# Filling the empty expert slots place by place from another queue, and scoring the first chunk ahead of the bias transpose

## What was changed

The eight fills of one expert each become five fills of one place each: fill `j` writes places `128 j` to `128 j + 127` of all eight experts, from SyncE's queue between the loads of `x`. Tile `t` of the stage can reach no place past `128 (t + 1) - 1`, so the scatters of the first choice of tiles 0 to 4 each wait for one fill. The writes to the spare rows go to SyncE's queue too. The router's weights and the bias are loaded ahead of the second chunk of `x`. TensorE turns and scores the first chunk before it turns the bias, and ScalarE copies them in that order.

```diff
-        slots_ready = sem("slots_ready")
+        filled = [sem(f"filled{j}") for j in range(SLOT_TILES)]
+        meta_ready = sem("meta_ready")
...
+            def fill(sp, j):
+                if j == 0:
+                    sp.wait_ge(empty_made, 1)
+                places = slots[0:SLOTS, :].rearrange("(e j p) d -> j p e d", e=NE, p=P)
+                sp.dma_start(places[j], empty[:, j:j + 1, :].to_broadcast([P, NE, ROW])).then_inc(filled[j], 16)
+
+            def fill_spare(sp):
+                for m in range(2):
+                    sp.dma_start(resid[m][N:N + CAP, :].rearrange("(p j) d -> p j d", p=P), empty[:, :, 0:D]).then_inc(spare_ready, 16)
...
             def tensor(pe):
-                pe.wait_ge(consts, 1)
-                pe.wait_ge(first_loaded, 48)
                 nc.tensor.transpose(start.bank, b1_nat[:], ident[0:NE * KF, 0:NE * KF]).then_inc(b1_turned, 1)
                 pe.wait_ge(b1_out, 1)
 
             def scalar(act):
-                act.wait_ge(empty_made, 1)
-                for e in range(NE):
-                    act.dma_start(slots[e * CAP:(e + 1) * CAP, :].rearrange("(p j) d -> p j d", p=P), empty[:]).then_inc(slots_ready, 16)
-                for m in range(2):
-                    act.dma_start(resid[m][N:N + CAP, :].rearrange("(p j) d -> p j d", p=P), empty[:, :, 0:D]).then_inc(spare_ready, 16)
                 act.wait_ge(b1_turned, 1)
                 nc.scalar.activation(b1T[:], start.bank, ACT.Copy).then_inc(b1_out, 1)
...
                         load(0, 0, 0)
+                        start.sync(sp)
                         load(1, 1, 0)
-                        start.sync(sp)
-                        with sp.Fori(1, NCH // 2) as i:
+                        start.fill(sp, 0)
+                        load(2, 0, 1)
+                        for j in (1, 2, 3):
+                            start.fill(sp, j)
+                        load(3, 1, 1)
+                        start.fill(sp, 4)
+                        for i in range(2, NCH // 2):
                             for q in range(2):
                                 load(2 * i + q, q, i)
+                        start.fill_spare(sp)
                         tables.sync(sp)
...
                         else:
+                            pe.wait_ge(consts, 1)
+                        norm_turn(pe, nb, 0, 0)
+                        if not project:
+                            pe.wait_ge(start.first_loaded, 48)
+                        score(0, 0)
+                        if not project:
                             start.tensor(pe)
-                        norm_turn(pe, nb, 0, 0)
-                        score(0, 0)
...
                     def head():
+                        evacuate(0, 0)
                         if not project:
                             start.scalar(act)
-                        evacuate(0, 0)
...
                             for j in range(CT):
+                                if m == 0 and c < 2 and k == 0 and c * CT + j < SLOT_TILES:
+                                    pool.wait_ge(filled[c * CT + j], 16)
                                 nc.gpsimd.indirect_dma_start(
...
-                        pool.wait_ge(slots_ready, 16 * NE * (m + 1))
+                        if m == 1:
+                            pool.wait_ge(meta_ready, 16 * NE)
```

More of the change, by code:

```diff
@@ L230, in scalar @@
             def scalar(act):
-                act.wait_ge(empty_made, 1)
-                for e in range(NE):
-                    act.dma_start(slots[e * CAP:(e + 1) * CAP, :].rearrange("(p j) d -> p j d", p=P), empty[:]).then_inc(slots_ready, 16)
-                for m in range(2):
-                    act.dma_start(resid[m][N:N + CAP, :].rearrange("(p j) d -> p j d", p=P), empty[:, :, 0:D]).then_inc(spare_ready, 16)
                 act.wait_ge(b1_turned, 1)
                 nc.scalar.activation(b1T[:], start.bank, ACT.Copy).then_inc(b1_out, 1)
-            start.sync, start.gpsimd, start.tensor, start.scalar = sync, gpsimd, tensor, scalar
+            start.sync, start.fill, start.fill_spare = sync, fill, fill_spare
+            start.gpsimd, start.tensor, start.scalar = gpsimd, tensor, scalar
             return start
@@ L1254, in body @@
                                 sp.dma_start(slots[e * CAP:(e + 1) * CAP, D:D + 2].rearrange("(p j) d -> p j d", p=P),
-                                             meta[:]).then_inc(slots_ready, 16)
+                                             meta[:]).then_inc(meta_ready, 16)
                         elif r % 2 == 0 and not (isinstance(x, int) and x == 0) and exists(x + 2):
```

## The program it belongs to

```python
def _L0_ffn_ref(x, w_router, b_router, w1, b1, w2, b2):
    # n = 4096 tokens, e = 8 experts, TOP_K = 2
    logits = xf.astype(jnp.float32) @ w_router + b_router
    gates = jax.nn.softmax(logits, axis=-1)
    topv, topi = jax.lax.top_k(gates, TOP_K)
    cap = max(1, int(CAP_FACTOR * n / e))                    # 640
...
    pos = jnp.cumsum(onehot, axis=0)[jnp.arange(n * TOP_K), e_flat] - 1
    keep = pos < cap
    posc = jnp.minimum(pos, cap - 1)
    buf = jnp.zeros((e, cap, d), x.dtype).at[e_flat, posc].add(jnp.where(keep[:, None], xf[tok], 0.0))
    h = jax.nn.gelu(jnp.einsum('ecd,edf->ecf', buf, w1) + b1[:, None, :], approximate=False)
    out = jnp.einsum('ecf,efd->ecd', h, w2) + b2[:, None, :]
...
x = x + 0.5 * _L0_ffn_ref(_layernorm(x, axis=-1), ...)
x = x + _L0_attn_ref(_layernorm(x, axis=-1), ...)
x = x + 0.5 * _L0_ffn_ref(_layernorm(x, axis=-1), ...)
```

## The kernel as it stood

| | us |
|---|---|
| time before, median of 3 (range) | 2341.17 (2340.52 to 2343.87) |
| the profiled execution, its own time | 2338.97 |
| its span in the profile | 2337.1 |
| busy TensorE matmul / VectorE / ScalarE / GpSimd | 2088.2 / 1940.8 / 1324.1 / 547.9 |

### Profiler output for the unedited kernel

One profiled execution on the slowest core, in us unless ns is written; L12 is line 12 of the kernel. 1 busy time (PEld: TensorE's weight loads), 2 busy tenths in 40 slices (PEclk: granted clock), 3 DMA queues, 4 the chain that ended last, 5 costly groups with the idle time before them and its releaser, 6 DMA issues. The chain is left out here.

```text
span 2337.1 us, 41805 instructions
## 1 busy us (share of the span) xinstructions
PE 2088.2 (89%) x16881; PEld 1172.9 (50%) x16881; DVE 1940.8 (83%) x3710; ACT 1324.1 (57%) x1453; POOL 547.9 (23%) x596
## 2 busy tenths in 40 slices
PE   4569996968999999999999999999999985639998
PEld 3469995533333333333333333333333334539998
DVE  5657774968999999999999999999999916737775
ACT  2323331210777777777777777777777781223332
POOL 5745554861000000000000000000000003635554
PEclk9979998985999999999999999999999997769999
DMA  7624445343000000010010000000001013514442
GB/s 252 221 64 122 120 120 128 135 158 89 6 33 21 23 34 28 16 35 33 9 38 33 13 31 33 24 19 33 30 14 39 9 42 119 174 65 113 112 110 56
DMA packets 99299, 161.01 MB, mean 69 GB/s; under 512 B 15524, under 2 KB 70116, under 8 KB 95972
## 3 DMA queue, kind: packets, MB, share of 16 engines
q1 hardware_dynamic: 78980, 124.35, 15.9%
q0 software_dynamic: 17664, 27.41, 6.0%
q10 hardware_dynamic: 2464, 6.60, 0.7%
HBM read 94.15 MB, written 67.85 MB: 69 GB/s over the span
## 5 line engine op out<-in xcount | busy, mean ns | idle before, releaser
L1387 DVE TENSOR_REDUCE mx<-pM 128x1 f32<-128x512 f32 x2032 | 1275.1, 683 | 43.8 <-PE pM L981 43.1
L1374 ACT ACTIVATE big<-pS 128x1024 f32<-128x1024 f32 x1024 | 1048.9, 1025 | 330.6 <-PE pS L1306 323.3
L1322 PE MATMUL pOv<-big,vh 128*32 128x256 f32 x8192 | 658.4, 393 | 15.8 <-ACT oe L1364 13.0
L981 PE MATMUL pM<-hk,hq 48*128 48x512 f32 x2032 | 590.4, 510 | 11.5 <-DVE mx L1387 3.5
L981 PEld LDWEIGHTS pM<-hk,hq 48*128 48x128 f32 x2032 | 237.8, 187 | 463.3 <-DVE mx L1387 442.0
L1306 PE MATMUL pS<-hq,hk 50*128 50x512 f32 x2048 | 459.7, 404 | 2.3 <-DMA hq<-mt 2.3
L1322 PEld LDWEIGHTS pOv<-big,vh 128*32 128x32 f32 x8192 | 162.7, 108 | 391.8 <-issue 212.2
L1442 POOL CAST mp<-mx 128x16 fp32r<-128x16 f32 x32 | 6.3, 197 | 1296.1 <-DVE mx L1395 1296.1
L871 ACT ACTIVATE hfe<-pHe,b1ce 128x640 f32<-128x640 f32 x128 | 101.9, 796 | 268.3 <-issue 195.7
L1306 PEld LDWEIGHTS pS<-hq,hk 50*128 50x128 f32 x2048 | 224.4, 188 | 19.7 <-issue 19.3
L596 POOL DMA_INDIRECT slots<-rowsr,destr x128 | 128.3, 1002 | 49.1 <-issue 37.6
(11 more groups left out here) (160 smaller groups left out, 2675.8 us busy)
## 6 DMA issues: line engine op xcount, KB each, us to landing
W<-L_ffn_w SPq DMA_DIRECT2D x32, 1024.0 KB, 8.4
XEe<-slots SPq DMA_DIRECT2D x16, 645.0 KB, 4.4
qk_parts<-spl SPq DMA_DIRECT2D x16, 512.0 KB, 2.8
qk_parts<-W SPq DMA_DIRECT2D x16, 512.0 KB, 2.8
hq<-qk_parts SPq DMA_DIRECT2D x32, 256.0 KB
hk<-qk_parts SPq DMA_DIRECT2D x32, 256.0 KB
attn<-oe SPq DMA_DIRECT2D x64, 128.0 KB
slots<-empty ACTq DMA_DIRECT2D x8, 645.0 KB, 10.8
```

The lines of the kernel that those rows point to most:

```text
L981: return nc.tensor.matmul(bank, q[r:r + QROWS, t * P:(t + 1) * P], k[r:r + QROWS, j * CHUNK:(j + 1) * CHUNK], start=True, stop=True)
L1322: ins = nc.tensor.matmul(pO[32 * j:32 * (j + 1), cols], vh[r // 2][:, u, e, :], pt[u % RING][:, g, e, cols], start=(u == 0 and part == 0), ...
L1374: nc.scalar.activation(pt[u % RING][:, g], pS[:, g], ACT.Exp, scale=DH ** -0.5).then_inc(exped, 1)
L1387: nc.vector.tensor_reduce(out=mx4[q][:, s:s + 1], in_=pM[:, bank[s], :], axis=AX.X, op=ALU.max).then_inc(m_reduced, 1)
```

## A guess before measuring

GpSimd's 64 scatters were taken to bound the first 120 us. 5.35 - 1.28 = 4.1 us, plus 0.3, summed to 4.4 us off 2341.17: 2336.8 us, range 2334.0 to 2340.2.

## On the chip

Run time stayed within half a per cent, down by 0.25%.

| | before | after |
|---|---|---|
| median of 20 executions each, side by side, us | 2342.07 (2337.06 to 2346.69) | 2336.94 (2327.53 to 2343.91) |
| ratio, 95% interval | | 0.9975 [0.9965, 0.9985] |
| span of the profiled execution, us | 2337.1 | 2325.7 |
| mean granted clock of that execution | 0.945 | 0.948 |

The kernel is 0.25% faster, 3.5 to 8.2 us by the interval (0.0015 and 0.0035 of 2342). The two profiled executions differ by 11.4 us, about twice the 5.1 us between the medians, so the spans must not be subtracted and called the gain. The profile after is of the fastest of its 20 executions.

The account below looks back on a forecast made before the run.

Parts of the forecast that it names:

- saving of 4.4 us: Whole kernel: 4.1 us net from the first chunk's chain plus 0.3 us from the load of `x`, off 2341.17 us.
- GpSimd's 64 scatters set the end, and the stage shifts as the first of them does: First 120 us: scatters run from 30.39 to 119.10 us; the stage ends earlier by as much as the first scatter starts earlier.
- the chunk waited 5.35 us for the bias copy, and the change removes that: First chunk's chain: normalisation ended at 9.71 us, TensorE turned it at 15.06; the change removes that 5.35 us wait.
- 1.28 us of table load would stay on the path: First chunk's chain: ScalarE's table load now stands between the turn and the first copy, taking 1.28 us off the gain.
- the first load of x would land 0.3 us sooner: Kernel start: the first load of `x` no longer shares DMA engines with fills, an estimated 0.3 us more gain.
- the bias behind the first scoring costs nothing: After the first scoring: the bias transpose stands where VectorE is choosing experts and does not wait for it.
- the fills did not hold the first scatter, and in their new form land before one at 26 us: Before the first scatter: eight fills had landed near 21 us, ahead of 30.39; smaller pieces should land before about 26 us.

## Review

### Why the forecast time was right, and where its reasons were not

**The time.** 2336.8 us was forecast and 2336.94 measured. An agreement to 0.1 us is luck: the forecast started from 2341.17 us, 0.9 below the 2342.07 measured beside the change, and its saving of 4.4 us was less than what the profiles show. The stage that the change touches ended 6.0 us earlier, which on 2342.07 us is a ratio of 0.9974, against the measured 0.9975 [0.9965, 0.9985]; the forecast's 4.4 us are 0.9981, within the interval too. The main cause of the gain is that the fills and the spare writes left ScalarE's queue. With these on SyncE's queue and the old order kept (the bias turned before the first chunk), the first scatter came at 25.21 us, and with the whole change at 25.26, against 30.39 before.

**That GpSimd's 64 scatters set the end, and the stage shifts as the first of them does.** This held to within 0.9 us. The first scatter moved 5.13 us, the last 6.02, and the experts' first load 6.03. Of the 0.9 us, 0.6 was a wait of the kernel before at its seventh chunk, for earlier scatters to land, and 0.3 were longer scatters after it. Why those landed sooner after the change was not tested. In the four kernels of the experiments the last scatter followed the first by 87.5 to 88.3 us, against 88.71 before and 87.82 after, so this part varies by some tenths from kernel to kernel.

**That the chunk waited 5.35 us for the bias copy, and the change removes that.** The wait was read rightly: TensorE's first turn moved from 15.06 to 9.89 us. What kept the bias copy was not followed back. The forecast had the eight fills issued until about 10 us, but not that ScalarE ran nothing else meanwhile, nor the two writes to the spare rows behind them. The timeline of the kernel before has the links:

```profile
2.16 7.72 ACTq L233 DMA_DIRECT2D slots<-empty  x8
...
9.91 1.39 ACTq L235 DMA_DIRECT2D resid<-empty  x1
11.34 2.12 ACTq L235 DMA_DIRECT2D out<-empty  x1
...
11.73 0.34 PE L227 MATMUL pTr<-ident,b_nat 64*128 64x64 f32 x1 [11.73 <-DMA b_nat<-L_ffn_b]
...
14.78 0.22 ACT L237 ACTIVATE b1T<-pTr 128x64 f32<-128x64 f32 x1
```

The rows marked ACTq are DMA issues, which the profile doesn't count as ScalarE's busy time. ScalarE issued ten of them from 2.16 to 11.34 + 2.12 = 13.46 us, then loaded its table from 13.49 to 14.77 and copied the bias at 14.78, though TensorE had turned it by 12.07. With the order changed alone, the fills still issued by ScalarE, it started its table load at 13.91 us, and the first scatter gained only 1.80 us. With the two spare writes moved to SyncE's queue and nothing else changed, the scatter gained 2.78 us. The rest of the wait was the bias's own landing, at 11.73 us. With the fills on SyncE's queue behind it, it was there at 6.54 us; but in that kernel it was also loaded ahead of the second chunk of `x`, and issued at 2.28 us instead of 2.83. Which of the two brought it in sooner was not separated. So ScalarE's issues are shown as the cause of 2.78 of the 5.13 us, and the move of the fills together with the new order of the loads as the cause of the rest. The Trainium skill, in "Trainium Kernel Development and Optimization", Key Constraints, says that queues of several engines share the 16 DMA engines, and that issuing from several "only saves the sequencer's issue time". The trace agrees that there is such a time to save, 11.3 us of ScalarE for ten issues, and here it counted.

**That 1.28 us of table load would stay on the path.** This step failed and made the sum 1.28 us too small. The load was taken to start only after ScalarE's wait, as one later in the kernel does at 141.01 us. Here it started as soon as ScalarE was done with its issues: at 13.49 us behind the ten of the kernel before, at 10.01 us with two of them moved, 1.6 us before TensorE turned the bias, and at 0.72 us with the change, 11 us ahead of the copy that needs it. Why the later load came after its wait is not shown. Its length, 1.28 us in the kernel before and after, was the same. The Trainium skill, in "ScalarE: Activation LUTs", What ACT_TABLE_LOAD costs, has about 1283 ns for the load, and the trace agrees with 1.28 us. The Trainium skill, on the same page under Step-by-step, has the compiler place the load right before the activation; the rows here show that the wait of that activation can stand between the two.

**That the first load of x would land 0.3 us sooner.** It did not: VectorE began on it at 4.75 us, against 4.71 before. The 0.3 us was an estimate without a row behind it, and it made good part of the 1.28 us taken off wrongly.

**That the bias behind the first scoring costs nothing.** This held. TensorE turned it at 16.52 us, and the first scatter, at 25.26 us, was within 0.05 us of the kernel with the fills moved and the bias first. The order thus neither gains nor costs once the fills are elsewhere.

**That the fills did not hold the first scatter, and in their new form land before one at 26 us.** The first half is true only of the wait for their landing, not of their issuing. The second was wrong of the last piece: it was issued at 16.47 us and took 13.2 us to land, to 29.7. When the first scatter was made to wait for all five fills, it came at 31.52 us, and 5.97 of the 6.03 us were lost. The change gets away with it because each scatter waits only for the place that it can reach; the fifth fill is not needed before the scatter at 37.15 us.

### What to carry to other kernels

Where an engine's first instruction is late and the profile says only "issue", look at the DMA issues in its own queue: they take its time without counting as busy, here 1.1 us each in the median for the fills. Move bulk transfers of a start-up phase to a queue whose engine has nothing else to do, behind the small loads that the first chain needs (here the bias then landed by 6.54 us instead of 11.73); and if they then land late, split them so that each consumer waits only for its own piece. When a change of a few microseconds is judged from two profiles, compare the times at the place where its stage ends, not the spans.

### What the runs showed of the hardware that was not expected

The same attention stage took 1339.9 to 1355.6 us in six profiles, with the same instructions in all six, and what differs is the clock that TensorE was granted:

| kernel profiled | attention, first score to last, us | granted clock, 580 to 590 us | matmuls in it | granted clock, 590 to 600 us | matmuls in it |
|---|---|---|---|---|---|
| the change | 1339.9 | 1.00 | 100 | 1.00 | 98 |
| fills alone (moved, old order kept) | 1346.2 | 0.50 | 60 | 0.99 | 100 |
| before | 1346.3 | 0.53 | 60 | 1.00 | 98 |
| before, with only the spare writes moved to SyncE | 1350.2 | 0.50 | 60 | 0.50 | 58 |
| order alone (new order, fills still from ScalarE) | 1352.5 | 0.50 | 60 | 0.61 | 68 |
| the change, but one wait for all fills | 1355.6 | 0.50 | 55 | 0.50 | 60 |

The stage begins at half clock, and how long it stays there differs. The change and the fills alone entered it at the same moment, 571.2 us, and one ran the stretch from 580 to 590 us at 1.00 and the other at 0.50; their stages differ by 6.3 us. So it is not the time of entry that decides, and what does was not found. The clock also fell a second time, between 1840 and 1880 us, in five of the six, and not in the profile of the change. Within 2 us before that fall TensorE had idled 1.2 us, waiting for VectorE. But in the profile of the change it idled for the same 1.20 us before the same matmul, at 1839.72 us, and its clock stayed at 1.00, so that idle alone does not decide either. An estimate from the granted clock in stretches of 10 us (the share missing to 1.00, times the length, summed over the stage) gives 4.1 us for the change, 11.2 for the fills alone, 11.5 for the kernel before, 16.7 with the spare writes moved, 18.7 for the order alone and 22.6 with one wait: the same order as the six lengths. This spread, several times the effect of most single changes here, also makes 5.1 us hard to see in a few executions: the 20 of the change range over 16.4 us, with a mean clock of 0.948 at 2327.53 us and 0.940 at 2343.82.
